# Patch taps gathered into contiguous rows, and two down tiles placed side by side on TensorE

## The diff under test

The images are copied once more, into a buffer `xe` in which the 332 values that a patch matmul reads lie side by side. For the first group ScalarE makes the two copies, for the others GpSimd. The next images are loaded when the copies are done. The first and third down tiles become matmuls of 64 weight columns, each for its own half of the PSUM partitions; the middle one keeps 128. Two scratch tiles, `pos_a` and `pos_b`, share space with `yw`. The four order lists are written anew (the first rows and what concerns the copies are shown).

```diff
-        xs = sb("xs", [128, G, WX])
+        xs = sb("xs", [128, G, WX + SW])
+        xe = sb("xe", [128, HALF + 1, G, NB])
...
+        def taps(a, z):
+            return xs[:, :, 2 * a:2 * a + SW * NB].rearrange("p b (n o) -> p b n o", o=SW)[:, :, :, 0:2 * (z - a):2] \
+                .rearrange("p b n o -> p o b n")
...
             def load(c):
                 if later(c):
-                    sp.wait_ge(patch_ps, c)
+                    sp.wait_ge(xe_done, 2 * c)
                     load_images(c)
...
             def patch(c, part):
-                    pe.wait_ge(ld_x, 32 * c + 32)
+                    pe.wait_ge(xe_done, 2 * c + 1)
                     take("M", emb_done, c + 1)
+                if part == 2:
+                    pe.wait_ge(xe_done, 2 * c + 2)
                 for k in range(2 * part, min(2 * part + 2, HALF + 1)):
                     last = nc.tensor.matmul(pM[:, 0:G * NB], wp[:, k].rearrange("p a c -> p (a c)"),
-                                            xs[:, :, 2 * k:2 * k + SW * (NB - 1) + 1:SW], start=k == 0,
+                                            xe[:, k].rearrange("p b n -> p (b n)"), start=k == 0,
                                             stop=k == HALF)
...
             def down(c, p):
-                for i in range(3):
-                    k = 3 * p + i
-                    last = nc.tensor.matmul(pY[:, 0:GT], w2s[:, p, i, :], hid[:, k % 6, :], start=i == 0, stop=i == 2)
-                last.then_inc(down_done, 1)
+                k = 3 * p % 6
+                for i, half in ((0, slice(0, C)), (2, slice(C, 2 * C))):
+                    nc.tensor.matmul(pY[half, 0:GT], w2s[:, p, i, half], hid[:, k + i, :], start=True, stop=False,
+                                     skip_group_check=True)
+                nc.tensor.matmul(pY[:, 0:GT], w2s[:, p, 1, :], hid[:, k + 1, :], start=False, stop=True,
+                                 skip_group_check=True).then_inc(down_done, 1)
...
+            def gather_taps(c):      # ScalarE, group 0 only
+                if later(c):
+                    return
+                act.wait_ge(ld_x, 32)
+                copy(xe[:, 0:4], taps(0, 4)).then_inc(xe_done, 1)
+                copy(xe[:, 4:HALF + 1], taps(4, HALF + 1)).then_inc(xe_done, 1)
...
+            def gather_taps(c):      # GpSimd, groups 1 to 7
+                if c == 0:
+                    return
+                pool.wait_ge(ld_x, 32 * c + 32)
+                pool.wait_ge(patch_ps, c)
+                P.tensor_copy(xe[:, 0:4], taps(0, 4)).then_inc(xe_done, 1)
+                P.tensor_copy(xe[:, 4:HALF + 1], taps(4, HALF + 1)).then_inc(xe_done, 1)
...
 GPSIMD_ORDER = """
-position.0 ln1.0 ln1_out.0 ln1.1 ln1_out.1 position.1 ln2.0 ln2_out.0 ln1.2 ln1_out.2 rope.0 rope_low.0 position.2
+ln1.0 position.0 ln1_out.0 taps.1 ln1.1 ln1_out.1 taps.2 taps.3 position.1 ln2.0 ln2_out.0 ln1.2 taps.4 ln1_out.2
```

More of the change, by code:

```diff
@@ L63 @@
 TENSOR_ORDER = """
[L64 to L123, removed]
+patch.0.0 patch.0.1 patch.0.2 patch.0.3 tokens.0 xt1.0 values1.0 queries.0.0 queries.0.1 queries.0.2 queries.0.3
@@ new lines @@
+s1.0.0.0 s1.0.0.1 position.0 s1.0.1.0 patch.1.0 s1.0.1.1 patch.1.1 mt1.0.0 patch.1.2 patch.1.3 mt1.0.1 st1.0.0.0
+tokens.1 st1.0.0.1 st1.0.1.0 st1.0.1.1 av1.0.0 s1.0.2.0 s1.0.2.1 s1.0.3.0 mt1.0.2 s1.0.3.1 st1.0.2.0 patch.2.0
+mt1.0.3 st1.0.2.1 patch.2.1 patch.2.2 patch.2.3 st1.0.3.0 av1.0.1 st1.0.3.1 xt1.1 av1.0.2 queries.1.0 queries.1.1
+values1.1 av1.0.3 queries.1.2 queries.1.3 yt1.0 position.1 s1.1.0.0 s1.1.0.1 proj1a.0 s1.1.1.0 mt1.1.0 proj1b.0
+s1.1.1.1 tokens.2 st1.1.0.0 st1.1.0.1 patch.3.0 patch.3.1 patch.3.2 mt1.1.1 patch.3.3 st1.1.1.0 av1.1.0 st1.1.1.1
@@ new lines @@
+s1.1.2.0 xt2.0 s1.1.2.1 p2a.0 av1.1.1 p2b.0 s1.1.3.0 mt1.1.2 s1.1.3.1 xt1.2 st1.1.2.0 st1.1.2.1 mt1.1.3 rst.0.0
+rst.0.1 rst.0.2 st1.1.3.0 values1.2 st1.1.3.1 av1.1.2 s2.0.0 queries.2.0 queries.2.1 av1.1.3 s2.0.1 mt2.0.0
+queries.2.2 queries.2.3 st2.0.0 mt2.0.1 s2.0.2 yt1.1 av2.0.0 st2.0.1 position.2 av2.0.1 s1.2.0.0 s1.2.0.1 s2.0.3
+proj1a.1 mt2.0.2 s1.2.1.0 proj1b.1 st2.0.2 mt2.0.3 tokens.3 av2.0.2 st2.0.3 s1.2.1.1 mt1.2.0 st1.2.0.0 av2.0.3
+st1.2.0.1 patch.4.0 patch.4.1 patch.4.2 yt2.0 patch.4.3 s1.2.2.0 mt1.2.1 s1.2.2.1 proj2a.0 proj2b.0 st1.2.1.0
@@ new lines @@
+mt1.2.2 xt2.1 st1.2.1.1 av1.2.0 p2a.1 av1.2.1 st1.2.2.0 st1.2.2.1 p2b.1 s1.2.3.0 xt3.0 s1.2.3.1 av1.2.2 logits.0
+gate.0.0 mt1.2.3 up.0.0 xt1.3 gate.0.1 st1.2.3.0 rst.1.0 st1.2.3.1 rst.1.1 gate.0.2 up.0.1 rst.1.2 av1.2.3 gate.0.3
+s2.1.0 mt2.1.0 values1.3 up.0.2 s2.1.1 wtt.0 yt1.2 st2.1.0 mt2.1.1 up.0.3 wb.0.0 queries.3.0 wb.0.1 gate.0.4 wb.0.2
+up.0.4 s2.1.2 av2.1.0 gate.0.5 queries.3.1 down.0.0 gate.0.6 st2.1.1 proj1a.2 wb.0.3 up.0.5 s2.1.3 proj1b.2 av2.1.1
+up.0.6 gate.0.7 queries.3.2 down.0.1 mt2.1.2 position.3 gate.0.8 up.0.7 tokens.4 mt2.1.3 up.0.8 st2.1.2 gate.0.9
@@ new lines @@
+queries.3.3 down.0.2 s1.3.0.0 gate.0.10 av2.1.2 up.0.9 st2.1.3 patch.5.0 s1.3.0.1 patch.5.1 s1.3.1.0 av2.1.3
+s1.3.1.1 gate.0.11 yt2.1 up.0.10 patch.5.2 mt1.3.0 patch.5.3 up.0.11 mt1.3.1 st1.3.0.0 st1.3.0.1 proj2a.1 down.0.3
+proj2b.1 st1.3.1.0 st1.3.1.1 xt2.2 av1.3.0 s1.3.2.0 p2a.2 s1.3.2.1 sum.0 p2b.2 s1.3.3.0 av1.3.1 s1.3.3.1 xt3.1
+mt1.3.2 logits.1 mt1.3.3 gate.1.0 st1.3.2.0 rst.2.0 xt1.4 up.1.0 st1.3.2.1 gate.1.1 rst.2.1 rst.2.2 gate.1.2 av1.3.2
+s2.2.0 up.1.1 wtt.1 st1.3.3.0 wb.1.0 s2.2.1 gate.1.3 wb.1.1 st1.3.3.1 up.1.2 mt2.2.0 gate.1.4 wb.1.2 st2.2.0 up.1.3
@@ new lines @@
+queries.4.0 s2.2.2 av2.2.0 up.1.4 gate.1.5 mt2.2.1 down.1.0 s2.2.3 gate.1.6 values1.4 up.1.5 st2.2.1 wb.1.3 mt2.2.2
+queries.4.1 queries.4.2 gate.1.7 down.1.1 av2.2.1 st2.2.2 queries.4.3 mt2.2.3 up.1.6 gate.1.8 st2.2.3 av2.2.2 up.1.7
+s1.4.0.0 s1.4.0.1 av1.3.3 gate.1.9 up.1.8 av2.2.3 s1.4.1.0 s1.4.1.1 yt2.2 gate.1.10 down.1.2 up.1.9 proj2a.2 yt1.3
+proj2b.2 up.1.10 gate.1.11 mt1.4.0 s1.4.2.0 position.4 up.1.11 s1.4.2.1 proj1a.3 proj1b.3 down.1.3 tokens.5 sum.1
+st1.4.0.0 xt3.2 mt1.4.1 st1.4.0.1 logits.2 mt1.4.2 gate.2.0 st1.4.1.0 av1.4.0 gate.2.1 xt2.3 st1.4.1.1 up.2.0 p2a.3
@@ new lines @@
+st1.4.2.0 av1.4.1 gate.2.2 st1.4.2.1 up.2.1 p2b.3 wtt.2 s1.4.3.0 gate.2.3 wb.2.0 up.2.2 s1.4.3.1 wb.2.1 gate.2.4
+up.2.3 av1.4.2 down.2.0 gate.2.5 rst.3.0 up.2.4 wb.2.2 rst.3.1 gate.2.6 wb.2.3 xt1.5 up.2.5 rst.3.2 values1.5
+mt1.4.3 gate.2.7 down.2.1 st1.4.3.0 s2.3.0 st1.4.3.1 up.2.6 gate.2.8 s2.3.1 mt2.3.0 patch.6.0 up.2.7 gate.2.9
+st2.3.0 up.2.8 patch.6.1 av2.3.0 s2.3.2 queries.5.0 av1.4.3 up.2.9 queries.5.1 gate.2.10 down.2.2 mt2.3.1
+queries.5.2 s2.3.3 up.2.10 patch.6.2 gate.2.11 mt2.3.2 yt1.4 patch.6.3 mt2.3.3 st2.3.1 up.2.11 queries.5.3
@@ new lines @@
+position.5 st2.3.2 av2.3.1 down.2.3 proj1a.4 av2.3.2 st2.3.3 s1.5.0.0 proj1b.4 av2.3.3 s1.5.0.1 tokens.6 yt2.3
+s1.5.1.0 s1.5.1.1 mt1.5.0 patch.7.0 patch.7.1 patch.7.2 patch.7.3 st1.5.0.0 proj2a.3 st1.5.0.1 proj2b.3 mt1.5.1
+sum.2 xt2.4 st1.5.1.0 av1.5.0 st1.5.1.1 p2a.4 s1.5.2.0 s1.5.2.1 av1.5.1 xt3.3 s1.5.3.0 s1.5.3.1 logits.3 gate.3.0
+p2b.4 mt1.5.2 up.3.0 st1.5.2.0 gate.3.1 gate.3.2 xt1.6 wtt.3 st1.5.2.1 gate.3.3 wb.3.0 up.3.1 rst.4.0 wb.3.1 up.3.2
+mt1.5.3 gate.3.4 up.3.3 av1.5.2 wb.3.2 gate.3.5 rst.4.1 rst.4.2 up.3.4 st1.5.3.0 gate.3.6 st1.5.3.1 up.3.5 down.3.0
@@ new lines @@
+up.3.6 values1.6 s2.4.0 gate.3.7 queries.6.0 wb.3.3 up.3.7 s2.4.1 queries.6.1 mt2.4.0 gate.3.8 av1.5.3 st2.4.0
+up.3.8 gate.3.9 down.3.1 gate.3.10 up.3.9 up.3.10 s2.4.2 av2.4.0 gate.3.11 s2.4.3 yt1.5 mt2.4.1 down.3.2 queries.6.2
+mt2.4.2 queries.6.3 up.3.11 st2.4.1 position.6 st2.4.2 mt2.4.3 down.3.3 proj1a.5 st2.4.3 s1.6.0.0 av2.4.1 s1.6.0.1
+proj1b.5 av2.4.2 s1.6.1.0 av2.4.3 s1.6.1.1 tokens.7 yt2.4 proj2a.4 proj2b.4 s1.6.2.0 mt1.6.0 xt2.5 mt1.6.1 s1.6.2.1
+p2a.5 st1.6.0.0 st1.6.0.1 mt1.6.2 p2b.5 st1.6.1.0 av1.6.0 st1.6.1.1 xt1.7 sum.3 st1.6.2.0 av1.6.1 xt3.4 rst.5.0
@@ new lines @@
+gate.4.0 up.4.0 logits.4 st1.6.2.1 gate.4.1 up.4.1 gate.4.2 rst.5.1 values1.7 s1.6.3.0 rst.5.2 av1.6.2 gate.4.3
+wtt.4 s2.5.0 s2.5.1 s1.6.3.1 wb.4.0 gate.4.4 up.4.2 wb.4.1 mt2.5.0 s2.5.2 wb.4.2 up.4.3 mt2.5.1 st2.5.0 down.4.0
+mt2.5.2 gate.4.5 st2.5.1 up.4.4 av2.5.0 st2.5.2 av2.5.1 up.4.5 gate.4.6 mt1.6.3 s2.5.3 up.4.6 st1.6.3.0 wb.4.3
+gate.4.7 st1.6.3.1 up.4.7 down.4.1 gate.4.8 mt2.5.3 queries.7.0 up.4.8 av2.5.2 gate.4.9 queries.7.1 av1.6.3 st2.5.3
+up.4.9 gate.4.10 yt1.6 up.4.10 av2.5.3 down.4.2 queries.7.2 queries.7.3 yt2.5 position.7 gate.4.11 proj2a.5 s1.7.0.0
@@ new lines @@
+up.4.11 proj2b.5 s1.7.0.1 down.4.3 proj1a.6 s1.7.1.0 s1.7.1.1 proj1b.6 mt1.7.0 sum.4 st1.7.0.0 st1.7.0.1 mt1.7.1
+xt3.5 s1.7.2.0 av1.7.0 s1.7.2.1 up.5.0 gate.5.0 logits.5 st1.7.1.0 mt1.7.2 gate.5.1 st1.7.1.1 st1.7.2.0 up.5.1
+av1.7.1 st1.7.2.1 xt2.6 av1.7.2 p2a.6 gate.5.2 s1.7.3.0 s1.7.3.1 p2b.6 gate.5.3 wtt.5 up.5.2 wb.5.0 up.5.3 gate.5.4
+rst.6.0 wb.5.1 mt1.7.3 up.5.4 gate.5.5 down.5.0 up.5.5 rst.6.1 st1.7.3.0 gate.5.6 wb.5.2 rst.6.2 wb.5.3 st1.7.3.1
+gate.5.7 up.5.6 down.5.1 s2.6.0 up.5.7 gate.5.8 s2.6.1 av1.7.3 up.5.8 yt1.7 s2.6.2 gate.5.9 mt2.6.0 down.5.2
@@ new lines @@
```

(35 more changed lines are left out.)

166 lines of the change are left out of this document (72 added, 94 removed).

## The computation

```python
p = _unfold(x, 64, 25, 64, 12)                      # B=32, 82 patches, 64*25 values each
h = gelu(einsum('bnk,kd->bnd', p, weight) + bias)   # 1600 values -> 64 channels
...
for e in range(8):                                  # 170 hidden values per expert
    hh = silu(flat @ w1[e].T) * (flat @ w3[e].T)
    out = out + weights[:, e:e + 1] * (hh @ w2[e].T)
```

## The kernel as it stood

| | |
|---|---|
| time, median of 3 runs | 556.98 us |
| profiled execution, its own time | 547.99 us |
| span of that execution | 546.1 us |
| TensorE matmul busy (PE) | 469.8 us, 86% |
| VectorE (DVE), ScalarE (ACT), GpSimd (POOL) busy | 333.6, 218.0, 145.1 us |
| mean granted TensorE clock | 0.809 of full |
| chain of work that ended last, by engine | PE 69%, DVE 10% |
| in it, the down matmuls (`pY`, line 767) | 10% of the span |
| in it, the patch matmuls (`pM`, line 517) | 9% of the span |

### Profiler output for the unedited kernel

The page is one execution under the profiler, slowest core; times in us unless marked ns, Lnnn a source line. Parts: engine busy times, 40 slices in busy tenths (PEclk is TensorE's granted clock), DMA queues, the critical chain, the costliest instruction groups (busy, mean ns, idle before and its releaser), DMA issues.

```text
span 546.1 us, 9951 instructions
## 1 busy us (share of the span) xinstructions
PE 469.8 (86%) x3352; PEld 347.4 (64%) x3352; DVE 333.6 (61%) x1037; ACT 218.0 (40%) x522; POOL 145.1 (27%) x197
## 2 busy tenths in 40 slices
...
GB/s 204 144 146 2 201 38 114 79 74 2 38 114 2 2 0 70 89 2 2 152 7 1 1 4 5 2 2 7 1 1 2 7 2 1 1 8 1 6 2 6
...
## 3 DMA queue, kind: packets, MB, share of 16 engines
q1 hardware_dynamic: 12060, 20.39, 17.6%
...
## 4 chain that ended last, share of the span: by engine, by line
PE 69%; DVE 10%; issue 5%; ACT 3%; POOL 1%; DVEq 0%; ACTq 0%; POOLq 0%
PE pY L767 10%; PE pG L490 9%; PE pM L517 9%; PE pS L490 7%; PE pM L490 7%; PE pU L490 7%; PE pA L490 4%; PE pA L619 2%; PE pM L550 2%; PE pY L490 2%; PE pS L640 1%; PE pT L692 1%; PE pT L702 1%; DVE hid L1255 1%; DVE gb L1247 1%
## 5 line engine op out<-in xcount | busy, mean ns | idle before, releaser
L517 PE MATMUL pM<-xs,wp 128*128 128x332 f32 x112 | 67.9, 762 | 17.6 <-DMA xs<-in_x 17.2
L993 ACT ACTIVATE th<-pG 114x336 f32<-114x336 f32 x96 | 43.1, 449 | 75.1 <-PE pG L490 74.0
L1247 DVE SCALAR_TENSOR_TENSOR gb<-th,pG 114x336 f32<-114x336 f32 x96 | 48.0, 500 | 30.3 <-ACT th L993 29.6
L767 PE MATMUL pY<-hid,w2s 114*128 114x336 f32 x192 | 62.0, 460 | 0.7 <-DVE hid L1255 0.7
L1255 DVE TENSOR_TENSOR hid<-gb,pU 114x336 f32<-114x336 f32 x96 | 48.0, 500 | 20.5 <-PE pU L490 13.3
L517 PEld LDWEIGHTS pM<-xs,wp 128*128 128x128 f32 x112 | 27.6, 257 | 44.2 <-issue 44.0
L490 PE MATMUL pG<-xt,wh 128*114 128x336 f32 x96 | 44.0, 459 | 5.9 <-DVE gb L1247 3.5
L490 PE MATMUL pU<-xt,wh 128*114 128x336 f32 x96 | 42.3, 441 | 5.5 <-DVE hid L1255 5.5
L767 PEld LDWEIGHTS pY<-hid,w2s 114*128 114x128 f32 x192 | 35.9, 197 | 14.4 <-issue 1.9
L1412 POOL TENSOR_TENSOR resb<-res,sm 83x256 f32<-83x256 f32 x8 | 5.8, 726 | 129.1 <-DVE h L1136 118.4
L1049 DVE TENSOR_REDUCE nm<-pS 83x8 f32<-83x664 f32 x32 | 26.9, 842 | 16.7 <-PE pS L490 16.5
...
## 6 DMA issues: line engine op xcount, KB each, us to landing
...
```

The source lines that it names most:

```text
L517: last = nc.tensor.matmul(pM[:, 0:G * NB], wp[:, k].rearrange("p a c -> p (a c)"), xs[:, :, 2 * k:2 * k + SW * (NB - 1) + 1:SW], start=k == 0,
L767: last = nc.tensor.matmul(pY[:, 0:GT], w2s[:, p, i, :], hid[:, k % 6, :], start=i == 0, stop=i == 2)
L993: nc.scalar.activation(th[:, :], pG[0:HT_ROWS, 0:GT], ACT.Tanh, scale=0.5).then_inc(th_done, 1)
L1247: V.scalar_tensor_tensor(gb[:, k % 3, :], th[:, :], 1.0, pG[0:HT_ROWS, 0:GT], ALU.add, ALU.mult).then_inc(gb_done, 1)
```

## A guess before measuring

The prediction took the kernel to be bound by TensorE, with matmuls busy for 86% of the span. Gains of 17 us (patch) and 17 us (down) less 5 us for waits made 29 us: 527 us, 508 to 545 in 8 cases of 10.

## Measured

New time over old: 1.0375, so slower.

The changed kernel takes 570.68 us, the median of 4 runs (569.67 to 573.28), beside 556.74 us for the kernel before (4 runs): a ratio of 1.0375, 95% interval 1.0321 to 1.0429. It is slower by 14 us, where 30 us less was forecast.

The account below looks back on a forecast made before the run.

Parts of the forecast that it names:

- I take 5 us off the gain: On TensorE, once its work is shorter, waits on VectorE and GpSimd show more; 5 us allowed for them.
- The clock as the cause by itself: Theory posed after the measurement: removed TensorE work is given back by a lower granted clock; no chance stated.
- Patch matmuls: On TensorE, contiguous reads cut an instruction from 606 to about 400 ns: 23 us busy, 17 us on the chain.
- The copies: On GpSimd, 2,324 values per partition and group: at most about 6 us a group, 7 groups, engine 27% busy.
- Down matmuls: On TensorE, side by side matmuls make two of three cost one: 20 us, say 17 us on the chain.
- The forecast of the slower side: GpSimd copies queue before early layer norms, clock near 0.6, no patch gain: 20 us lost, 577 us; slower had 0.07.

## Afterwards

### Why the prediction was wrong

**The main cause: the rewritten orders of the steps.** The prediction of 527 us (528 by its own sum, 557 less 29) added 17 us saved by the patch matmuls and 17 us by the down product, took 5 us off, and took the four rewritten order lists as neutral. They were not. The new orders alone, put on the kernel before with strided patch reads, whole down matmuls and no copies, took 592.4 us where the kernel before took 552.4: 7.2% slower. The whole change with the old orders took 535.5 us where the kernel before took 550.7: 2.6% faster. Three pairs that differ in the orders alone agree: 7.2% without either part, 6.5% with the copies and contiguous patch (ratios to before 1.053 and 0.9891), and 6.5% with both parts (1.0375 and 0.9744). So the orders lose some 36 us and the rest of the change gains about 14, half of the 29 us that were added up. The step that failed is "I take 5 us off the gain" as the whole price of further waits, with nothing for the orders: they cost 36 us. A rewritten list is a term of its own, in a kernel whose engines each take their steps strictly in the written order.

**Where the orders lose it.** Between the two kernels that have the copies, contiguous patch matmuls and whole down matmuls and differ in the orders alone, the new orders add 18.4 us of TensorE idle time and 16.1 us to the busy time of the same instructions. The first is waits: gate matmuls wait 11.7 us for VectorE in place of 2.1. Three waits of 2.43, 2.27 and 1.98 us, two of gate and one of up matmuls, come about while VectorE ranks the router's experts ahead of a tile that TensorE needs at once; with the old orders no gate wait is longer than 1.1 us and no up wait longer than 0.8. The longest gate wait, 3.60 us, is a collision with the copies; with the new orders and no copies the longest is 2.4 us. The second goes with a granted clock of 0.784 in place of 0.802; the down matmuls, instruction for instruction the same, take 479 ns on average in place of 448. In the other two pairs, with neither part and with both, whose profiled executions lie 49 and 40 us apart, the idle time grew by 17.7 and 13.2 us and the busy time by 31.1 and 26.8 us, at clocks of 0.771 in place of 0.809 and 0.769 in place of 0.815, so there the larger share goes with the clock. What in the new orders brings the clock down stays open: that the waits do is a guess that no run tested. Which of the lists, or which stretch of them, does most was not separated either.

**The clock as the cause by itself.** Less work on TensorE was not given back by the clock: side by side down matmuls alone gained 1.8%, the copies and contiguous patch alone 1.1%, and the whole change in the old orders ran at mean clocks of 0.803 to 0.815, within the 0.789 to 0.825 of the kernel before beside it. The lower clock of the changed kernel, 0.769 to 0.776, came with the orders: the new orders alone, with no work taken away, ran at 0.771 to 0.785.

**Patch matmuls: the mechanism and the size were right.** 23 us less busy time were forecast, on the ground that a contiguous read is not held back as one at a step of 12 values is, and 19.6 us came (67.9 to 48.3 us). The strided read was the limit: 606 ns per instruction before, 431 after. The Trainium skill, SBUF — State Buffer, section "Door 1: The DMA port swizzle", says that reads which leave a 16-byte line at each access pay a penalty; the trace agrees, at a step of 48 bytes.

**The copies: the size was wrong.** At most about 6 us of GpSimd time a group was forecast (by its own figures, 726 ns for 256 values, 2,324 values are 6.6 us), and 2.5 + 1.9 = 4.4 us came, but the cost was sought on the wrong engine. While GpSimd copies, VectorE's small casts (conversions to another number format) stand: one of 4 values per partition took 4.79 us, with TensorE behind it for 4.71 us. With the copies cut to 4 values per partition the contiguous patch, in the old orders, gained 4.0% in place of 1.1%, which makes the copies' cost about 16 us (10 to 22), three times the 5 us allowed for all added waits. Not in these 16 us is the start, where the first patch begins at 21.6 us in place of 17.2 (ScalarE's copy takes 4.4 us) and its result is taken up at 28.6 us in place of 25.7; ScalarE's copy was whole in the kernel with the cut copies, too.

**Down matmuls: right direction, half the size.** 20 us less busy time were forecast on the ground that two side by side matmuls cost one. 8.2 us came in the old orders with copies (60.0 to 51.8 us), and 11.5 us in the new orders with copies (65.3 to 53.8 us). In the old orders the 128 half-width instructions take 25.2 us, 197 ns each, so a pair takes 394 ns where a whole instruction takes 60.0 / 192 = 313, a ratio of 1.26; and the 64 full-width ones behind the pairs take 26.6 us, 416 ns each. The pair overlaps, but not for the price of one, and the full-width instruction behind it got longer. The forecast's own figures, 44 ns for each side by side instruction where one alone would need 71, already put a pair at 1.24 of one and not at 1. This part alone, in the old orders, brought 1.8%, 10 us, where 17 were forecast.

**The forecast of the slower side** named 577 us, near the measured 570.7, but by copies that stand ahead of the layer norms in GpSimd's queue and a clock that stays low early on. Its sum also takes the 5 us of added waits off the loss where they belong on top of it (30 us, 587), so that the number came near is luck. The mechanism was not it: TensorE's waits for the layer norm's result on GpSimd grew only from 5.0 to 6.6 us, and the same copies in the old orders gave a faster kernel.
